# Row statistics of the last stage taken in the second attention, and the gated side one tile further behind

## What was changed

The row statistics of the last stage are no longer taken by VectorE and GpSimd tile by tile. VectorE's residual of the second attention also accumulates the row sum (`zsum`), ScalarE turns it into a negative mean and accumulates the squares of the centred row (`row_squares`, one batch behind, in the order of the second attention), and GpSimd makes the inverse roots for 16 tiles at once, twice (`row_scales`). The normalised tile is now (x - mean) times rstd, in two GpSimd passes as before. Hidden transposes and down matmuls are one step further behind (i - 2 and i - 3), with three buffers of `zh`; in VectorE's step the gated product now comes ahead of the down bank's emptying, and its maximum after it. The ternary passes are cut into halves of 128x1024, one per step in the first 12 steps of the second attention; the clips follow 6, 5 and 4 steps before its end. The hardware loop of that stage is written out.

```diff
         def loop3(eng, step):
-            step(0, 0)
-            with eng.Fori(0, (NB - 4) // 4) as it:
-                for k in range(1, 5):
-                    step(it * 4, k)
-            for k in range(1, 5):
-                step(NB - 4, k)
+            for k in range(NB + 1):
+                step(k // 4 * 4, k % 4)
...
-        zg, zh = sb("zg", [P, 2, 512], F32, p4), sb("zh", [P, 2, FF], F32, p4)
+        zg, zh = sb("zg", [P, 2, 512], F32, p4), sb("zh", [P, 3, FF], F32, p4)
...
-            for i in range(first, NT + 3):
+            for i in range(first, NT + 4):
...
 # GpSimd
+                def quantise(i, part_):
+                    cols = slice(part_ % 2 * (KF * D // 2), (part_ % 2 + 1) * (KF * D // 2))
+                    if part_ < 2:
+                        pool.wait_ge(t_mean, 3)
+                        pool.tensor_scalar(raw[:, i, cols], raw[:, i, cols], wscale[:, i:i + 1], ROUND, ALU.mult, ALU.add).then_inc(t_quant, 1)
+                    else:
+                        pool.wait_ge(t_quant, 4 * i + part_ - 1)
+                        pool.tensor_scalar(ternary[i][:, cols], raw[:, i, cols], -ROUND, 1.0, ALU.add, ALU.mult).then_inc(t_quant, 1)
...
-                    if c in (4, 5, 7):
-                        quantise((4, 5, 7).index(c))
...
+                groups = (0, NB // 2)
+                def row_scales(g):
+                    b, end = groups[g], (groups + (NB,))[g + 1]
+                    rows = slice(b * TB, end * TB)
+                    pool.wait_ge(r_sq, nth(TB * end))
+                    pool.sem_inc(pool_goes, 1)
+                    pool.tensor_scalar(zvar[:, rows], zsq[:, rows], 1.0 / D, LN_EPS, ALU.mult, ALU.add).then_inc(r_eps, 1)
+                    pool.wait_ge(r_eps, nth(g + 1))
+                    pool.tensor_tensor(zrstd[:, rows], zvar[:, rows], half[:, 0:1].to_broadcast([P, (end - b) * TB]), ALU.pow).then_inc(r_rstd, 1)
                 def step3(b0, k):
+                    b = b0 + k
+                    if b < 12:
+                        pool.wait_ge(a_row, nth(2 * (b + 3)))
+                        quantise(b // 4, b % 4)
                     if inside(b0, k + 3, NB):
-                        batch_normalise(pool, b0 + k + 3)
+                        batch_normalise(pool, b + 3)
+                    if last(b0, k, 4):
+                        row_scales(0)
 # GpSimd, step4
+                    if i == 4:
+                        row_scales(1)
...
                     n = i + 5
                     if tile(n):
-                        pool.wait_ge(z_stats, nth(n + 1))
-                        pool.sem_inc(pool_goes, 1)
-                        pool.tensor_scalar(zve[:, :], zmv[:, n % 2, 1:2], LN_EPS, 1.0, ALU.add, ALU.mult).then_inc(z_eps, 1)
-                        pool.wait_ge(z_eps, nth(n + 1))
-                        pool.tensor_tensor(zrs[:, :], zve[:, :], half[:, 0:1], ALU.pow).then_inc(z_rstd, 1)
-                        pool.wait_ge(z_rstd, nth(n + 1))
+                        pool.wait_ge(r_rstd, nth(sum(n >= first_ * TB for first_ in groups)))
                         pool.wait_ge(z_xT, nth(n - 3))
                         pool.sem_inc(pool_goes, 1)
-                        pool.tensor_scalar(zxn[:, n % 4, :], x_all[:, n, :], zrs[:, 0:1], 0.0, ALU.mult, ALU.add).then_inc(z_xm, 1)
-                        pool.tensor_scalar(znm[:, :], zmv[:, n % 2, 0:1], zrs[:, 0:1], -1.0, ALU.mult, ALU.mult).then_inc(z_nm, 1)
+                        pool.tensor_scalar(zxn[:, n % 4, :], x_all[:, n, :], zmean[:, n:n + 1], 1.0, ALU.add, ALU.mult).then_inc(z_xm, 1)
                         pool.wait_ge(z_xm, nth(n + 1))
-                        pool.wait_ge(z_nm, nth(n + 1))
                         pool.sem_inc(pool_goes, 1)
-                        pool.tensor_scalar(zxn[:, n % 4, :], zxn[:, n % 4, :], znm[:, 0:1], 1.0, ALU.add, ALU.mult).then_inc(z_xn, 1)
+                        pool.tensor_scalar(zxn[:, n % 4, :], zxn[:, n % 4, :], zrstd[:, n:n + 1], 0.0, ALU.mult, ALU.add).then_inc(z_xn, 1)
...
 # ScalarE
+                def row_squares(b):
+                    pair = slice(b * TB, (b + 1) * TB)
+                    act.wait_ge(a_res, nth(TB * (b + 1)))
+                    act.activation(zmean[:, pair], zsum[:, pair], ACT.Copy, scale=-1.0 / D).then_inc(r_mean, 1)
+                    act.wait_ge(r_mean, nth(b + 1))
+                    for t in range(TB):
+                        n = b * TB + t
+                        act.wait_ge(r_sq, nth(n))
+                        act.activation(squares[:, :], x_all[:, n, :], ACT.Square, bias=zmean[:, n:n + 1],
+                                       accum_out=zsq[:, n:n + 1]).then_inc(r_sq, 1)
 # ScalarE, step4: hidden transposes' copy
-                    n = i - 1
+                    n = i - 2
...
 # ScalarE, step4: down bank of even tiles
-                    n = i - 2
+                    n = i - 3
...
+                    if i == 1:
+                        row_squares(NB - 1)
 # ScalarE, step3
+                    if inside(b0, k, NB) and b >= 1:
+                        row_squares(b - 1)
                     if inside(b0, k + 1, NB):
                         exp3(b + 1, 1 - par)
 # VectorE, step4
-                    n = i + 5
-                    if tile(n):
-                        dve.wait_ge(z_nm, nth(n - 1))
-                        dve.wait_ge(z_stats, nth(n))
-                        dve.bn_stats(zst6[:, :], x_all[:, n, :])
-                        dve.drain()
-                        dve.bn_aggr(zmv[:, n % 2, :], zst6[:, :]).then_inc(z_stats, 1)
+                    n = i + 4
+                    if tile(n):
+                        dve.wait_ge(z_xn, nth(n + 1))
+                        dve.tensor_reduce(zmax2[:, 0:1], zxn[:, n % 4, :], AXX, ALU.max, apply_absolute_value=True).then_inc(z_max, 1)
+                    n = i + 1
+                    if tile(n):
+                        dve.wait_ge(z_hT, nth(n - 2))
+                        dve.wait_ge(z_u, nth(n + 1))
+                        dve.wait_ge(z_silu, nth(n + 1))
+                        dve.scalar_tensor_tensor(out=zh[:, n % 3, :].rearrange("p (h m) -> p h m", h=2), in0=u_banks,
+                                                 scalar=zdeq[:, n % 3, 1:2], in1=zg[:, :, :], op0=ALU.mult, op1=ALU.mult).then_inc(z_h2, 1)
                     n = i - 3
                     if tile(n) and n % 2 == 1:
                         dve.wait_ge(z_rd, nth(n + 1))
                         dve.wait_ge(z_d, nth(n + 1))
                         dve.scalar_tensor_tensor(out=x_all[:, n, :], in0=d_bank[:, 0:D], scalar=zrd[:, n % 4:n % 4 + 1],
                                                  in1=x_all[:, n, :], op0=ALU.mult, op1=ALU.add).then_inc(z_resd, 1)
...
                     if tile(n):
                         dve.wait_ge(z_h2, nth(n + 1))
-                        dve.tensor_reduce(zmax2[:, 1:2], zh[:, n % 2, :], AXX, ALU.max, apply_absolute_value=True).then_inc(z_h, 1)
+                        dve.tensor_reduce(zmax2[:, 1:2], zh[:, n % 3, :], AXX, ALU.max, apply_absolute_value=True).then_inc(z_h, 1)
 # VectorE, step3
                             dve.scalar_tensor_tensor(out=x_all[:, (b - 1) * TB + t, :], in0=o_b[:, t * D:(t + 1) * D], scalar=ainv[:, t:t + 1],
-                                                     in1=x_all[:, (b - 1) * TB + t, :], op0=ALU.mult, op1=ALU.add).then_inc(a_res, 1)
+                                                     in1=x_all[:, (b - 1) * TB + t, :], op0=ALU.mult, op1=ALU.add,
+                                                     accum_out=zsum[:, (b - 1) * TB + t:(b - 1) * TB + t + 1]).then_inc(a_res, 1)
...
-                    if done_before(b0, k):
-                        for i in range(3):
-                            dve.wait_ge(t_quant, 2 * i + 2)
+                    for i in range(3):
+                        if last(b0, k, 6 - i):
+                            dve.wait_ge(t_quant, 4 * i + 4)
                             dve.tensor_scalar(ternary[i][:, :], ternary[i][:, :], -1.0, 1.0, ALU.max, ALU.min).then_inc(t_clip, 1)
 # TensorE, step4: hidden transposes, then down matmuls
-                    n = i - 1
+                    n = i - 2
...
-                    n = i - 2
+                    n = i - 3
```

More of the change, by code:

```diff
@@ L267, in flamingo @@
             "t_ones", "t_part", "t_total", "t_mean", "t_quant", "t_clip", "t_turn", "t_act", "t_dve", "t_rnd"))
-        z_stats, z_eps, z_rstd, z_xn, z_max, z_dq, z_xq = (counted(n) for n in (
-            "z_stats", "z_eps", "z_rstd", "z_xn", "z_max", "z_dq", "z_xq"))
-        z_dq0, z_deq, z_h2, z_rd, z_nm, z_xm = (counted(n) for n in ("z_dq0", "z_deq", "z_h2", "z_rd", "z_nm", "z_xm"))
+        z_xn, z_max, z_dq, z_xq = (counted(n) for n in ("z_xn", "z_max", "z_dq", "z_xq"))
+        z_dq0, z_deq, z_h2, z_rd, z_xm = (counted(n) for n in ("z_dq0", "z_deq", "z_h2", "z_rd", "z_xm"))
+        r_mean, r_sq, r_eps, r_rstd = (counted(n) for n in ("r_mean", "r_sq", "r_eps", "r_rstd"))
```

(37 more changed lines are left out.)

## What the kernel has to compute

```python
# x, ctx: (16, 256, 256) f32; every layer is gated by tanh and added to x
x = x + tanh(g_xattn[0]) * L0_xattn(layernorm(x), ctx, ...)   # 16 heads of 64, causal, K/V shared
x = x + tanh(g_ffn[0])   * L0_ffn(layernorm(x), ...)          # low rank, gelu, 1024 wide
x = x + tanh(g_xattn[1]) * L1_xattn(layernorm(x), ctx, ...)   # one head of 256, with biases
x = x + tanh(g_ffn[1])   * L1_ffn(layernorm(x), ...)

def layernorm(x):
    m, v = mean(x), var(x)            # over the last axis
    return (x - m) / sqrt(v + 1e-5)

def L1_ffn(x, w_gate, w_up, w_down):  # 256 -> 1024 -> 256
    gate = silu(bitlinear(x, w_gate)); up = bitlinear(x, w_up)
    return bitlinear(gate * up, w_down)

def bitlinear(x, w):                  # act_quant per row, weight_quant per matrix
    sx = 127 / clip(max|x|, 1e-5);  xq = clip(round(x * sx), -128, 127) / sx
    sw = 1 / clip(mean|w|, 1e-5);   wq = clip(round(w * sw), -1, 1) / sw
    return xq @ wq.T
```

## Where the time went without the edit

| | |
|---|---|
| median of 3 runs | 893.86 us (890.43 to 896.59) |
| the profiled execution's own time | 894.13 us |
| its span | 892.3 us, granted TensorE clock 0.994 of full speed |
| TensorE busy | 852.7 us, 96% |
| VectorE busy | 607.5 us, 68% |
| ScalarE busy | 640.6 us, 72% |
| GpSimd busy | 477.0 us, 53% |

### One profiled run, no edit

How to read it: one execution, slowest core, us unless ns; L and a number is a source line. 1 busy time by engine, 2 the same in 40 slices (tenths; PEclk the granted TensorE clock), 3 DMA queues, 4 the chain that set the end, 5 groups by cost and what they waited for, 6 DMA issues and landing times. The chain is left out here.

```text
span 892.3 us, 22955 instructions
## 1 busy us (share of the span) xinstructions
PE 852.7 (96%) x6928; PEld 718.9 (81%) x6928; DVE 607.5 (68%) x2172; ACT 640.6 (72%) x1785; POOL 477.0 (53%) x973
## 2 busy tenths in 40 slices
PE   8899999999999999999999999989899998898897
PEld 7788998888889888888888876657798895566665
DVE  3466666666666666666667766666777776988885
ACT  4687777777887777778878678745444446888886
POOL 3655355455535554553554634275455555777771
PEclk9999999999999999999999999999999999999999
DMA  8410110011011101101012200000222210001011
GB/s 209 129 49 2 47 47 19 29 47 47 0 47 47 41 6 47 47 0 47 24 34 85 96 1 1 1 1 1 72 72 71 71 48 1 17 32 36 25 37 48
DMA packets 31411, 37.47 MB, mean 42 GB/s; under 512 B 6016, under 2 KB 22528, under 8 KB 31360
## 3 DMA queue, kind: packets, MB, share of 16 engines
q1 hardware_dynamic: 31072, 36.85, 12.8%
q10 hardware_dynamic: 288, 0.00, 0.0%
HBM read 24.26 MB, written 12.58 MB: 41 GB/s over the span
## 5 line engine op out<-in xcount | busy, mean ns | idle before, releaser
L545 POOL TENSOR_SCALAR probs<-probs,rowinv 128x128 f32<-128x128 f32 x256 | 97.1, 379 | 158.5 <-DVE rowinv L930 157.0
L704 ACT ACTIVATE probs<-probs,negmax 128x256 f32<-128x256 f32 x256 | 127.9, 500 | 0.0
L546 POOL TENSOR_SCALAR probs<-probs,rowinv 128x256 f32<-128x256 f32 x256 | 123.7, 483 | 0.0
L1280 PE MATMUL banks<-ident,probs 128*128 128x128 f32 x768 | 106.8, 274 | 2.5 <-POOL probs L546 2.5
L924 DVE CUSTOM_DVE_ANT_0 probs<-banks,mask 128x256 f32<-128x256 f32 x256 | 107.4, 419 | 0.0
L930 DVE RECIPROCAL rowinv<-rowsum 128x4 f32<-128x4 f32 x128 | 22.4, 175 | 119.4 <-ACT probs L704 119.3
L1267 PE MATMUL banks<-k_sb,q_sb 64*128 64x256 f32 (+1 forms) x1024 | 101.0, 337 | 0.7 <-ACT q_sb L695 0.4
L702 ACT ACTIVATE probs<-probs,negmax 128x128 f32<-128x128 f32 x256 | 100.8, 394 | 0.8 <-DVE negmax L924 0.8
L1267 PEld LDWEIGHTS banks<-k_sb,q_sb 64*128 64x128 f32 x1024 | 85.2, 187 | 15.4 <-issue 11.1
L1294 PE MATMUL banks<-probsT,v_sb 128*64 128x256 f32 (+1 forms) x1024 | 97.3, 332 | 0.0
L1280 PEld LDWEIGHTS banks<-ident,probs 128*128 128x128 f32 x768 | 87.1, 141 | 5.5 <-POOL probs L546 4.7
(11 more groups left out here) (239 smaller groups left out, 2391.9 us busy)
## 6 DMA issues: line engine op xcount, KB each, us to landing
x_all<-in_x_dram SPq DMA_DIRECT2D x16, 256.0 KB, 2.8
ctx_sb<-in_ctx_dram SPq DMA_DIRECT2D x16, 256.0 KB, 3.0
ctx_turned_high<-cTH SPq DMA_DIRECT2D x16, 256.0 KB, 2.4
ctx_turned_low<-cTL SPq DMA_DIRECT2D x16, 256.0 KB, 2.6
acH<-ctx_turned_high SPq DMA_DIRECT2D x16, 256.0 KB, 2.7
acL<-ctx_turned_low SPq DMA_DIRECT2D x16, 256.0 KB, 2.9
out_dram<-x_all SPq DMA_DIRECT2D x16, 256.0 KB, 2.1
raw<-in_L_xattn_W_q_dram SPq DMA_DIRECT2D x1, 1024.0 KB, 7.5
```

The source lines that it names most:

```text
L545: pool.tensor_scalar(probs[:, r, 0:P], probs[:, r, 0:P], rowinv[:, r, 0:1], 1.0, ALU.mult, ALU.mult)
L546: pool.tensor_scalar(probs[:, r, P:BLK], probs[:, r, P:BLK], rowinv[:, r, 1:2], 1.0, ALU.mult, ALU.mult).then_inc(norm_done, 1)
L704: act.activation(probs[:, r, P:BLK], probs[:, r, P:BLK], ACT.Exp, bias=negmax[:, r, 1:2], scale=-1.0, accum_out=rowsum[:, r, 1:2]).then_in ...
L1280: i = pe.transpose(pT_bank[h][:, n * P:(n + 1) * P], probs[:, r, c:c + P], ident[:, :])
```

## Forecast, written ahead of the run

The prediction took waits between engines in the last stage, with no engine full, as the bound. It summed 893.9 - 17 (tiles) + 2 (squares) - 2 (entry) + 1 (end) to about 878, and predicted 877 us, range 868 to 888.

## Measured

New time over old: 0.9722, so faster.

The changed kernel takes 868.54 us (median of 4 runs, 868.0 to 869.17), against 893.24 us for the kernel before: a ratio of 0.9722, 95% interval 0.9706 to 0.9739. The profiled execution's span is 867.1 us, at a granted TensorE clock of 0.998.

The account below looks back on a forecast made before the run.

Parts of the forecast that it names:

- a chain of waits between the engines: Last stage: no engine is full; the chain between engines stretches a tile to 4.43 us.
- its sum for the last stage: Last stage: 0.58 us less a tile over about 30 tiles, 17 us gained.
- The period of a tile: Last stage: a tile takes 4.43 us before, read from two products two tiles apart, and 3.85 us after.
- the late emptying of the down bank: Last stage: down matmuls stood 1.26 us for VectorE to empty their bank, behind row statistics in its order.
- the hidden transposes one step too close: Last stage: hidden transposes need the scaling ScalarE has just finished; one step later they no longer do.
- ScalarE and TensorE after: Last stage: ScalarE keeps 3.8 to 3.9 us a tile, TensorE under 4.0 with overlapped ends counted.
- The squares: Second attention: two squares of about 0.47 us per batch plus accumulator reads, mostly hidden; 2 us of loss allowed.
- The earlier stages: Entry of the second attention: ternary passes leave, where TensorE reaches only 16.61 of 20 us; 2 us back.
- The extra step at the end: End of the last stage: the extra pipeline step costs about 1 us, its transposes and down matmuls filling idle slots.
- The way to the other side: Second attention: squares delay TensorE 1.6 us in 15 batches, last stage gives only 12: 906 us; slower by over 1%, 0.05.

## Looking back

### Why the prediction was right, and where it was mis-sized

The forecast was 877 us, 868 to 888; 868.5 us came, at the lower edge. The direction was right, and the largest cause of the outcome is shown: VectorE's own instructions set the period of the last stage, and the row statistics left its order. With the statistics put back there, their result unused, the changed kernel took 880.5 us in place of 868.5, and the tile 4.03 us in place of 3.69. The mechanism that the prediction put first, a chain of waits between the engines, was not the limit, and that its sum for the last stage still came out near is partly luck. The rest came from the stages before, which the sum had taken to come out even.

- **The period of a tile.** The sum used 4.43 us for a tile before and 3.85 after, 17 us over 30 tiles. Over 31 tiles the mean was 4.19 before, by turns 4.02 and 4.48: the two neighbours that were read happened to hold 4.38 and 4.47. After, it was 3.69, since TensorE then runs a tile's work without a gap. The two errors nearly cancel, by luck: 17 us forecast, 15.6 us measured.
- **What stretched it.** The prediction gave a chain between engines as the reason, with the late emptying of the down bank and the hidden transposes one step too close. That was TensorE's view of it. With nothing but the hidden transposes and down matmuls put one step further behind (the lag), the kernel took 891.8 us and 4.12 us a tile, and through most of the stage VectorE waited for no other engine. With the statistics moved and the lag undone it took 873.7 us and 3.85 us a tile. The lag was worth 5 us on top of the moved statistics (873.7 to 868.5), and about 2 us without them (893.7 to 891.8).
- **ScalarE and TensorE after.** ScalarE was expected to keep 3.8 to 3.9 us a tile and TensorE just under 4.0; that added up the lengths of records that overlap. Successive ScalarE instructions of the last stage start up to 0.13 us before the one ahead ends, and matmul ends are modelled. The starts are what count: after the change they show 3.69 us for TensorE's whole step, in which it waits for nothing.
- **The squares.** Two us of loss were allowed for the squares of the rows, which ScalarE now takes in the second attention. The regular step of that stage was 7.12 us without the squares and 7.145 with them, 0.4 us over 16 batches: they fell into ScalarE's wait for the exponentials' bias, which went from 20.5 to 12.3 us in 40 us.
- **The earlier stages.** This is the mis-sized term: 2 us were forecast to come back at the entry of the second attention, where GpSimd's ternary passes leave. The three edits there (the loop written out, the passes in halves and moved, VectorE's clips of the ternary weights moved late) alone brought the kernel to 884.3 us, a ratio of 0.9889 or 9.9 us. Three things were in it, and at the entry itself it was the clips, which the prediction did not price. They stood in VectorE's first step of that stage, 0.69 us each, and TensorE waited 2.55 us behind them; the wait was followed by a granted clock of 0.50 from 640.0 to 642.5 us. The step took 10.6 us, 9.96 with the loop alone written out, and 7.4 with the clips moved. The hardware loop cost 3.5 us in all (890.2 us with it written out alone), which the prediction did not price either. And GpSimd's long passes had cost time earlier, in the second stage, where they held VectorE: four normalising instructions took 6.93 us and take 1.38 us once the passes are gone, and TensorE's idle time of 2.40 us behind them went too. With the passes put back there, the changed kernel took 871.1 us.
- **The extra step at the end.** One us was forecast; from the last product to the end it went from 11.8 to 13.1 us.
- **The way to the other side,** squares ahead of the exponentials that delay TensorE by 1.6 us a batch, did not happen: it was 0.02 us a batch.

The sum as it should have been: 15.6 us from the tiles, 6.8 in the second attention, 3.5 before it, 0.6 in the passage between it and the first tile, less 1.3 at the end: 25.2 us between the profiled spans of 892.3 and 867.1 us.

### What to carry to other kernels

Before a wait of TensorE is put down to a pipeline that is too short, look at the engine that releases it. If that engine has no idle time but waits on its own results, more distance brings next to nothing (4.19 to 4.12 us a tile here), and taking work from it is what helped (4.03 to 3.69). A period that alternates must be averaged over many tiles, not read off two. When an edit moves a long instruction, look for what it held up where it stood: the passes, clips and loop turns of this change were worth 10 us, and each could be seen in the trace of before. The passes showed as a VectorE record that was too long, the clips as a wait of TensorE behind them, the loop turns as an idle time put down to nothing.

### What the runs showed of the hardware

VectorE's normalising instruction on a 128x256 f32 tile in SBUF took 0.40 us alone and up to 2.46 us beside GpSimd's long instructions, and the record shows it as busy, not as waiting. In the kernel before, each of the four in a row ended 0.13 to 0.15 us after one of GpSimd's instructions, so one VectorE instruction got through for each of GpSimd's. VectorE's subtractions of 128x512 that read from PSUM did not lengthen: two took 1.29 us beside a GpSimd pass of 1.90 us in the kernel before, and 1.29 us in the changed kernel. GpSimd's instructions did not lengthen either (its 128x1024 sum took 2.41 us beside them and 2.40 in the changed kernel). The Trainium skill, SBUF — State Buffer, in the section "SBUF: two separate sides", says that VectorE and GpSimd share a port pair as an exclusive lock, for a VectorE instruction in a two-port mode or with two SBUF inputs, and that the one that comes second "fully blocks". The end times and the 6.93 us against 1.38 agree with a block; in which mode VectorE's instruction ran, the trace does not show.

The same idle time of TensorE did not always cost the same. In the kernel before, 2.40 us without a matmul ended at 591.13 us, and from 592.5 to 595.0 us the granted clock was 0.50, the lower level of 1.2 GHz (windows of before):

```profile
592.50:595.00 2.50, 2.50 (x9) 2.11 (x9) 1.74 (x5) 0.69 (x1) 2.33 (x4) 0.50 0.00 0
```

With the passes put back into the changed kernel there were 2.41 us of idle at the same place, and the clock stayed (windows of that kernel):

```profile
592.50:595.00 2.50, 2.50 (x16) 2.00 (x15) 1.82 (x5) 1.61 (x3) 2.33 (x4) 1.00 0.00 0
```

Nine matmul records stand in one, sixteen in the other, and from the end of the idle time to the next chunk's transposes it took 4.93 us in the one and 3.39 in the other. Two more kernels have the idle time: with the lag alone 2.38 us were followed by 0.50, with the loop written out alone 2.38 us left the clock at 1.00. Why it fell in two of the four is open. The difference of 1.5 us is found again at the first value matmul of the second attention: 631.3 us with the clock fallen in the kernel before and 629.9 with the passes put back, where the changed kernel, without the idle time, has 627.8 us.

The hardware loop cost more than its turns: besides 0.85 us at each visible turn, the regular steps inside it took 7.25 us against 7.12 written out. Why the steps inside are slower was not tried.
